# Second attention and feed-forward stage run as one pipeline over pairs of token tiles

**Profile.** One profiled execution on the slowest core, in us unless ns is written; L12 is line 12 of the kernel. 1 busy time (PEld: TensorE's weight loads), 2 busy tenths in 40 slices (PEclk: granted clock), 3 DMA queues, 4 the chain that ended last, 5 costly groups with the idle time before them and its releaser, 6 DMA issues.

```text
span 352.3 us, 8257 instructions
## 1 busy us (share of the span) xinstructions
PE 264.8 (75%) x2762; PEld 223.2 (63%) x2762; DVE 259.0 (74%) x684; ACT 174.1 (49%) x383; POOL 179.5 (51%) x234
## 2 busy tenths in 40 slices
PE   5688578887787969959999999723754576587954
PEld 4587455665566948839999987422533355487854
DVE  5899769999998387524666755665766766999992
ACT  3668466666662051225666644403322236568761
POOL 2545727898875017187776705476755345430000
PEclk9989969999999566978999999955555559999998
DMA  7115300103101100012443451111110000000001
GB/s 250 52 32 197 159 2 4 60 3 87 31 0 33 32 1 0 0 32 67 107 106 96 98 72 40 37 30 40 45 30 22 16 2 0 2 1 31 17 31 45
DMA packets 14145, 16.78 MB, mean 48 GB/s; under 512 B 2288, under 2 KB 11504, under 8 KB 13984
## 3 DMA queue, kind: packets, MB, share of 16 engines
q1 hardware_dynamic: 11840, 11.72, 10.7%
q0 software_dynamic: 2272, 4.66, 6.1%
HBM read 11.72 MB, written 4.65 MB: 46 GB/s over the span
## 4 chain that ended last, share of the span: by engine, by line
DVE 39%; PE 22%; issue 19%; POOL 12%; DMA 4%; ACT 2%; DVEq 0%; SPq 0%; POOLq 0%; ACTq 0%
POOL arena_f L1766 5%; DVE arena_f L1232 5%; DVE xn L1164 4%; POOL arena_f L1774 4%; DVE rowmax L1222 4%; DVE arena_f L1608 3%; DMA arena_f<-xn_rows,ids 3%; DVE arena_f L1627 2%; PE ps L455 2%; DVE moments L1148 2%; POOL rstd L1676 2%; PE ps L578 2%; DVE arena_f L1598 2%; PE ps L442 2%; DVE xT_lo L1169 2%
## 5 line engine op out<-in xcount | busy, mean ns | idle before, releaser
L1766 POOL DMA_INDIRECT arena_f<-xn_rows,ids x39 | 37.1, 950 | 13.4 <-issue 13.4
L1774 POOL DMA_INDIRECT arena_f<-y_rows,slot_u x32 | 31.7, 992 | 20.1 <-DMA y_rows<-arena_f 11.4
L1676 POOL TENSOR_TENSOR rstd<-veps,minus_half 128x2 f32<-128x2 f32 x32 | 22.9, 715 | 29.9 <-DVE veps L1157 26.9
L1169 DVE TENSOR_TENSOR xT_lo<-ps,xT_hi 128x128 fp32r<-128x128 f32 (+1 forms) x63 | 21.5, 342 | 15.4 <-ACT xT_hi L974 7.1
L336 PE MATMUL ps<-xT_hi,w_hi 128*128 128x256 f32 x48 | 15.9, 332 | 13.1 <-issue 7.5
L1164 DVE TENSOR_SCALAR xn<-x,mv,rstd 128x128 f32<-128x128 f32 x32 | 16.1, 571 | 11.2 <-POOL rstd L1676 10.9
L629 PE MATMUL ps<-down_x,arena_f 128*128 x156 | 23.9, 275 | 0.1
L1427 DVE TENSOR_TENSOR arena_f<-arena_f,ps 128x176 f32<-128x176 f32 x39 | 13.2, 338 | 13.5 <-ACT arena_f L980 10.1
L909 ACT ACTIVATE arena_f<-arena_f 128x1024 f32<-128x1024 f32 x16 | 16.9, 1057 | 12.1 <-DVE arena_f L1232 12.1
L904 ACT COPY arena_f<-ps 128x512 f32<-128x512 f32 x32 | 17.4, 589 | 10.4 <-PE ps L455 10.4
L1222 DVE TENSOR_REDUCE rowmax<-ps 128x8 f32<-128x512 f32 x32 | 20.5, 682 | 1.4 <-PE ps L442 1.4
(11 more groups left out here) (204 smaller groups left out, 925.1 us busy)
## 6 DMA issues: line engine op xcount, KB each, us to landing
y_rows<-arena_f SPq DMA_DIRECT2D x39, 64.0 KB
arena_f<-in_moe SPq DMA_DIRECT2D x4, 496.0 KB, 3.9
down_x<-in_down SPq DMA_DIRECT2D x1, 1408.0 KB, 7.9
arena_f<-in_ctx SPq DMA_DIRECT2D x8, 128.0 KB, 2.3
xn_rows<-xn_all SPq DMA_DIRECT2D x4, 256.0 KB, 3.3
out<-x SPq DMA_DIRECT2D x8, 128.0 KB, 1.9
x<-in_x SPq DMA_DIRECT2D x1, 768.0 KB, 6.2
arena_f<-xn_rows,ids POOLq DMA_INDIRECT x39
```

What stands on the lines that cost most here:

```text
L1169: return dve.tensor_tensor(out, src, high.bitcast(F32), ALU.subtract).then_inc(S[done], 1)
L1676: pool.tensor_tensor(rstd[:, cols], veps[:, cols], minus_half[:], ALU.pow).then_inc(S[f"rstd{norm}"], 1)
L1766: pool.indirect_dma_start(xg[:, b % 4], None, xn_d, bass.IndirectOffsetOnAxis(ap=ids[:, b:b + 1], axis=0)).then_inc(S[f"xg_in{b % 4}"], 16)
L1774: pool.indirect_dma_start(y_g[:, j], None, y_d, bass.IndirectOffsetOnAxis(ap=slot_u[:, j:j + 1], axis=0)).then_inc(S[f"yg_in{g % 2}"], 16)
```

**Timings so far.**

| what | value |
|---|---|
| time, median of 3 runs | 352.67 us (352.36 to 361.74) |
| the profiled execution: its time / its span | 354.3 us / 352.3 us |
| busy share of the span: TensorE, VectorE, ScalarE, GpSimd | 75%, 74%, 49%, 51% |
| share of the chain that ended last: VectorE, TensorE, issue, GpSimd | 39%, 22%, 19%, 12% |
| statistics of pair 0 for the second attention done, root taken by GpSimd | 229.8 to 230.6 us |
| last knot computation before the feed-forward chain settles | 300.3 us |
| last add to x done, last store still to come | 350.0 us |

**Task.**

```python
x = x + L0_xattn(layernorm(x), ctx)      # 16 heads, unchanged
x = x + L0_ffn(layernorm(x))             # 8 experts, top 2, and a shared one, unchanged
x = x + L1_xattn(layernorm(x), ctx)
x = x + L1_ffn(layernorm(x))

def L1_xattn(q_in, c):                   # one head of width 128, one sequence at a time
    q = q_in @ Wq.T + bq; k = c @ Wk.T + bk; v = c @ Wv.T + bv
    return softmax(q @ k.T) @ v

def L1_ffn(x):
    h = round(256 * (x @ w1 + b1)) / 256           # width 512
    y = interp(h, 33 knots of exact gelu on -4..4) # piecewise linear
    y = round(256 * y) / 256
    return round(256 * (y @ w2 + b2)) / 256
```

**Modification.** The attention and the feed-forward of the second layer become one loop of steps r on each engine. In step r the attention works on pair r, the first half of the feed-forward (normalise, up product, knots) on pair r-1, the second half (gelu pair, interpolation, down product) on pair r-2, and the rounding and adding of the result on pair r-3. Both normalisations move to ScalarE as one activation per tile, with a scale and with a bias, -mean times the root, that GpSimd works out in two small operations. ScalarE loads the exp and gelu tables explicitly by activations of one element. TensorE gets three groups of six filler products. Buffers of the up and down results, of scores and of values are single where they were double; `y` takes the place of `base`, and `low` that of the expert weights.

```diff
-            for g in range(NPAIR - 2):
-                attend1(g, g % 2, g // 2)
...
-            for k in range(NITEM + 1):
-                if k + 3 < NITEM:
-                    ff_turn(k + 3)
-                if k + 2 < NITEM:
-                    ff_up(k + 2)
-                if k < NITEM:
-                    keep_warm(WARM_FF, 6)
-                if k >= 1:
-                    ff_down(k - 1)
+            q1_turn(0)
+            for r in range(NPAIR + 2):
+                a, up, down = r, r - 1, r - 2
+                if inside(up - 1, NPAIR):
+                    pe.wait_ge(S["n_ready"], up)
+                if inside(a, NPAIR):
+                    q1_proj(a)
+                    keep_warm(6, 2)
+                    scores1(a)
+                if inside(up, NPAIR):
+                    ff_turn(up)
+                    keep_warm(6, 2)
+                if inside(a, NPAIR):
+                    p1_turn(a)
+                if inside(up, NPAIR):
+                    ff_up(up)
+                if inside(a, NPAIR):
+                    values1(a)
+                if inside(a + 1, NPAIR):
+                    q1_turn(a + 1)
+                if inside(down - 1, NPAIR):
+                    pe.wait_ge(S["oq_ready"], down)
+                if inside(down, NPAIR):
+                    keep_warm(6, 1)
+                if inside(down, NPAIR):
+                    ff_down(down)
...
+            def normal(g, norm, to, ready):
+
+                act.wait_ge(S[f"rstd{norm}"], g + 1)
+                act.wait_ge(S[f"shift{norm}"], 2 * g + 2)
+                for i in range(2):
+                    t = 2 * g + i
+                    n = act.activation(to[:, i, :], x[:, t, :], ACT.Identity, scale=rstd[:, one(t)],
+                                       bias=shift[:, one(t)])
+                n.then_inc(S[ready], 1)
...
+            def load_table(f):
+
+                act.activation(spare[:, 0:1], quarter[0:1], f)
+
+
+            keep_y(NQ - 1)
+            load_table(ACT.Exp)
+            q1_normal(0)
+            for r in range(NPAIR + 3):
+                a, up, down = r, r - 1, r - 2
+                if inside(a, NPAIR):
+                    q1_high(a)
+                if inside(r - 3, NPAIR):
+                    ff_oq(r - 3)
+                if inside(down, NPAIR):
+                    ff_gelu(down)
+                if inside(a, NPAIR):
+                    q1_keep(a)
+                    if r >= 2:
+                        load_table(ACT.Exp)
+                if inside(up, NPAIR):
+                    ff_normal(up)
+                    ff_high(up)
+                if inside(a, NPAIR):
+                    exps1(a)
+                    keep_p1T(a)
+                    if r >= 1:
+                        load_table(ACT.Gelu)
+                if inside(a + 1, NPAIR):
+                    q1_normal(a + 1)
+                if inside(up, NPAIR):
+                    ff_n(up)
+                if inside(down, NPAIR):
+                    ff_yq(down)
...
+            add_shared(2)
+            for r in range(NPAIR + 3):
+                a, up, down = r, r - 1, r - 2
+                if inside(a, NPAIR):
+                    q1_low(a)
+                if r == 0:
+                    add_shared(3)
+                if inside(r - 3, NPAIR):
+                    ff_add(r - 3)
+                if inside(a + 1, NPAIR):
+                    combine(a + 1)
+                if inside(down, NPAIR):
+                    ff_diff(down)
+                if inside(a, NPAIR):
+                    diffs1(a)
+                if inside(down, NPAIR):
+                    ff_rise(down)
+                if inside(up, NPAIR):
+                    ff_low(up)
+                if inside(down, NPAIR):
+                    ff_y(down)
+                if inside(a, NPAIR):
+                    sums1(a)
+                    add_v(a)
+                if inside(up, NPAIR):
+                    ff_knots(up)
...
+                if norm >= 2:
+
+                    pool.tensor_scalar(shift[:, cols], mv[:, cols, 0], -1.0, 1.0, ALU.mult,
+                                       ALU.mult).then_inc(S[f"shift{norm}"], 1)
+                    hold(pool, f"rstd{norm}", g + 1)
+                    hold(pool, f"shift{norm}", 2 * g + 1)
+                    pool.tensor_tensor(shift[:, cols], shift[:, cols], rstd[:, cols],
+                                       ALU.mult).then_inc(S[f"shift{norm}"], 1)
...
+            gather_rows(0)
+            gather_rows(1)
+            rstds(0, 2)
+            gather_rows(2)
+            for g in range(NPAIR):
+                if g + 1 < NPAIR:
+                    rstds(g + 1, 2)
+                if g + 3 < NPAIR:
+                    gather_rows(g + 3)
+                rstds(g, 3)
```

More of the change, by code:

```diff
@@ L81 @@
 WARM_UP = 7
-WARM_FF = 4
 R_W8, R_POS, R_IOTA, R_ID = 0, 8, 136, 264
@@ L283, in two_layers @@
         n_, base_ = carve(arena_f, [2 * 1024] * 2)
-        low_, rise_, y_, yq_, oq_ = carve(arena_f[:, 7808:], [2 * 1024] * 4 + [2 * PW])
+        rise_, yq_, oq_ = carve(arena_f[:, 11904:], [2 * 1024] * 2 + [2 * PW])
+        low_ = down_x[:, 0:2 * 1024]
         n_i = n_.bitcast(I32).rearrange("p (s n) -> p s n", s=2)
@@ L292, in two_layers @@
         quarter = sb("quarter", [P, 1])
+        fT_hi_, fT_lo_ = carve(arena_r, [2 * PW, 2 * PW])
+        fT_hi = fT_hi_.rearrange("p (s n) -> p s n", s=2)
+        fT_lo = fT_lo_.rearrange("p (s n) -> p s n", s=2)
+        shift = sb("shift", [P, NT])
+        spare = sb("spare", [1, 2])
         ident = const[:, C_ID:C_ID + P]
@@ L702, in _, with keep_warm, q1_turn, q1_proj @@
                     up(n)
-            def q1_turn(g, s):
+            def keep_warm(n, bank):
+                for _ in range(n):
+                    pe.matmul(ps[:, bank, 0:PW], w_hi[:, 0:P], w_hi[:, 0:PW], start=True, stop=True)
+            def q1_turn(g):
                 pe.wait_ge(S["axn_ready"], g + 1)
-                if after(g, 1):
+                if g >= 1:
                     pe.wait_ge(S["axT_lo"], g)
+                    pe.wait_ge(S["apT_kept"], g)
                 for i in range(2):
-                    mm = pe.transpose(ps[:, 0, i * P:(i + 1) * P], xn[:, s, i, :], ident)
+                    mm = pe.transpose(ps[:, 0, i * P:(i + 1) * P], xn[:, g % 2, i, :], ident)
                 mm.then_inc(S["axT_done"], 1)
-            def q1_proj(g, s):
+            def q1_proj(g):
                 pe.wait_ge(S["axT_hi"], g + 1)
                 pe.wait_ge(S["axT_lo"], g + 1)
-                if after(g, 1):
+                if g >= 1:
                     pe.wait_ge(S["aq_kept"], g)
-                split3(pe, ps[:, 7, 0:PW], W_Q1, xT_hi[:, s], xT_lo[:, s]).then_inc(S["aq_done"], 1)
-            def scores1(g, s):
+                else:
+                    pe.wait_ge(S["sh_added"], 2)
+                split3(pe, ps[:, 7, 0:PW], W_Q1, xT_hi[:, g % 2], xT_lo[:, g % 2]).then_inc(S["aq_done"], 1)
+            def scores1(g):
                 pe.wait_ge(S["aq_kept"], g + 1)
-                if after(g, 2):
-                    pe.wait_ge(S["adiff"], g - 1)
+                if g >= 1:
+                    pe.wait_ge(S["adiff"], g)
                 for i in range(2):
@@ L745, in values1 @@
                 mm.then_inc(S["ao_done"], 1)
-            def keep_warm(n, bank):
-                for _ in range(n):
-                    pe.matmul(ps[:, bank, 0:PW], w_hi[:, 0:P], w_hi[:, 0:PW], start=True, stop=True)
[L753 to L764, removed]
@@ L788, in ff_turn @@
                     pe.wait_ge(S["fxT_lo"], k)
-                for i in range(nt):
-                    mm = pe.transpose(ps[:, 7, i * P:(i + 1) * P], xn[:, t // 2 % 2, t % 2 + i, :], ident)
+                else:
+                    pe.wait_ge(S["sh_added"], 3)
+                for i in range(2):
+                    mm = pe.transpose(ps[:, 4, i * P:(i + 1) * P], xn_all[:, 2 * k + i, :], ident)
                 mm.then_inc(S["fxT_done"], 1)
             def ff_up(k):
-                n = ITEMS[k][1] * P
@@ L795, in ff_up @@
                 pe.wait_ge(S["fxT_hi"], k + 1)
                 pe.wait_ge(S["fxT_lo"], k + 1)
-                if k >= 2:
-                    pe.wait_ge(S["n_ready"], k - 1)
+                if k >= 1:
+                    pe.wait_ge(S["n_ready"], k)
                 for c in range(FC):
[L800 to L803, removed]
+                    o = ps_[:, 1024 + c * PW:1024 + (c + 1) * PW]
+                    pe.matmul(o, bias_r[:, B_UP + c * P:B_UP + (c + 1) * P], ones_r[:], start=True, stop=False)
+                    mm = split3(pe, o, W_UP + c * P, fT_hi[:, k % 2], fT_lo[:, k % 2], first=False)
@@ L804, in ff_up @@
                 mm.then_inc(S["up_done"], 1)
             def ff_down(k):
-                nt = ITEMS[k][1]
-                n = nt * P
                 pe.wait_ge(S["yq_ready"], k + 1)
[L810 to L813, removed]
+                if k >= 1:
+                    pe.wait_ge(S["oq_ready"], k)
+                else:
```

(186 more changed lines are left out.)

80 lines of the change are left out of this document (22 added, 58 removed).

**Predicted.** ScalarE's ring was to set the step, above VectorE's floor of 343 us: from 230 us, about 22 us for steps 0 and 1, 80 for six full steps, 11 for step 8, 14 for step 9, giving 357 us, range 345 to 371.

**Outcome.** Slower: a run takes 5.8% more time than it did.

The changed kernel takes 373.3 us (median of 4 runs, 372.28 to 375.02) against 353.48 us before (median of 4, 352.36 to 361.74): slower by 5.8%, ratio 1.0577 with a 95% interval of 1.0508 to 1.0646. The profiled execution has a span of 370.6 us against 352.3.

A forecast was written before the change was run, and what follows sets the result against it.

The forecast's parts named there:

- VectorE's floor of 343 us: Whole kernel with VectorE full: about 10.6 us a step, 85 us for eight, plus filling and draining; not expected to be reached.
- ScalarE's ring: Fused full step: yq, TensorE's down product, then oq before the next gelu pair, in program order; about 13.4 us a step.
- 10.5 us of ScalarE's work and 2.9 us of waits: Full step: present work 6.7 us, normalising activations 1.2, two table loads; with down product, turns and semaphore gaps about 13.4 us.
- The one for the down product: ScalarE's wait in a full step: 2.2 us at the full clock, less 0.4 us filled by q1_high.
- The two for the turns: ScalarE's waits inside a full step for two turns, adding about 0.9 us.
- six full steps: The fused loop's steps between step 1 and step 8: 80 us, at about 13.4 us each.
- Step 8: Late step of the fused loop, after the six full steps: about 11 us.
- What follows: Step 9: tail of gelu, three VectorE operations, yq, down, oq, the last add and the store, about 14 us.
- The start: Steps 0 and 1, from pair 0's reciprocal root at 230 us: about 22 us, with GpSimd's gathers and two added operations.
- two loads of 1.28 us a step: Exp and gelu tables swapped in every full step, counted within ScalarE's 10.5 us of work.
- The rival named in the prediction: TensorE's clock stays at 0.50, up and down products double, about 3 us a step, near 378 us; slower by over 2% 0.40.
- the filler costs nothing: TensorE's filler products in the fused loop: said to cost nothing where TensorE waits anyhow.

**Why the prediction was wrong.**

**The outcome and its cause.** The fused kernel is 20.4 us slower (373.5 against 353.1 us, means of the runs), because each full step is a closed ring of in-order queues. ScalarE ends a step with `yq`, the rounding that feeds TensorE's down product. The rounding of that product on ScalarE (`oq`) and its add to x on VectorE both stand near the head of the next step's queues, ahead of work that doesn't need them. A full step is 14.5 us long while VectorE, ScalarE and TensorE are each busy for only 10.2 to 10.7 us of it. With nothing but this rounding and this add moved behind the exponentials and the interpolation, the kernel took 360.6 us: 12.9 of the 20.4 us are this one wait. With exp in place of gelu and no table loads besides, it took 356.0 us, 0.6% above the kernel before.

**The mechanism was right, the best estimate was not.** I said that VectorE's floor of 343 us would not be reached and that ScalarE's ring of `yq`, down product, `oq` and the gelu pair would set the step. The trace's chain through a full step is that ring, except in one of them, in which it goes from `oq` through VectorE's last add instead. The best estimate, 357 us, was little slower than before; the measured 373.3 us lay outside the range of 345 to 371.

**The step that failed: the waits in the ring were priced too low.** A full step was put at 13.4 us: 10.5 us of ScalarE's work and 2.9 us of waits. Its work measured 10.6 us. That agreement is partly luck. The four normalising activations were put at 0.3 us each, the price of an exponential of half the partitions, and take 0.48; the one-element activations that call the tables, 0.20 us each, were left out; the rest of ScalarE's work was put at 6.7 us a pair, about 1 us too much. The waits measured 3.7 to 4.4 us. The one for the down product was put at 1.8 us and took 2.1 in the five full steps that have it. The two for the turns (the transposes of the feed-forward input and of the exponentials) were put at 0.9 us together and took 1.3 to 1.6: the turns themselves ran at the lower clock in most steps, and so did TensorE's six fillers between them, which take 1.28 us where the ScalarE work beside them takes 1.0. The one for the up product wasn't in the sum at all and took 0.3 to 0.9 us in four of the six full steps. So six full steps took 87.1 us (253.1 to 340.2 us) where 80 were forecast.

**The drain was too short as well.** Step 8 was put at 11 us and took 13.3. In it the up product ran at 0.21 us a product, at the lower clock; with fillers that held the clock at 1.00 the same step took 11.9 us. What follows was put at 14 us and took 17.1: the down product of the pair before had been left out there (2.3 us), and the last down product ran at the lower clock, with a wait of 4.3 us where it is 2.1 in a full step. The start was right: 253.1 us where 252 was said. With 2.7 us between the span and the median time, these differences, 1.1, 7.1, 2.3, 3.1 and 2.7 us, make up the 16.3 us missed.

**Table loads are not an additive cost.** The prediction counted two loads of 1.28 us a step as ScalarE's work. Of the 12 loads between 253.1 and 353.5 us, seven are on the chain. But taking 19 us of loads and one-element activations out gave back 5.7 us, next to none of it in the steady steps, which stayed 14.5 us apart: VectorE's queue behind the last add is a second way round the ring, nearly as long. That the two edits together, the late rounding and the missing loads, gave back 17.5 us, about the sum of 12.9 and 5.7, says the same: the loads cost time in the first and last steps, and three of the four steady steps took 13.6 us with and without them.

**Fusion itself did gain, from a worse start.** The prediction set eight fused steps against the two stages of before. It didn't ask what the new steps would cost unfused. Run one after the other in the same order within the step they took 427.0 us (one run): 9.2 us a pair in attention, as before, and 13.5 us an item in the feed-forward, with VectorE busy for 5.7 of the 13.5. In the kernel before, an item took 5.6 us; there the turns ran three items and the up product two items ahead of the down product, with double buffers. Overlap brings 54 of those 73 us back. How the 73 us divide between the lost lead, the single buffers and the normalisations on ScalarE was not tested; what the trace shows are waits for the up and the down product, not work.

**The clock and the filler.** The rival named in the prediction, a clock that stays at 0.50 and 378 us, came about only in part: the granted clock is 0.64 in the first full step, 0.78 in one and 0.88 in the other four. In the step from 281.9 us it falls from 1.00 to 0.50 at about 289.5 us, behind two stretches in which TensorE waits, and is back at 293. The Trainium skill, TensorE: Matmul & The Clock Gate, section "Part 1: The HAM clock gate", has the throttled level as the default state that activity releases; this fall behind idle stretches agrees. With 18 more fillers a step in the waits the clock stayed at 1.00 and the kernel took 370.0 us, 3.5 less: it gained 5.6 us between the first `yq` and the seventh and lost 2.1 in the steps before. Without any filler it took 377.4, 3.9 more. So "the filler costs nothing" was nearly right as a whole, and the lower clock is a lesser part of the loss than the wait for the down product.

**What stays open.** With the late rounding a step is still 13.6 us, with 10.3 us of VectorE's work and a wait of 2.3 us for the values behind the up product. The one full step of the kernel with both edits in which the clock was 1.00 took 12.05 us, so more filler on top of the late rounding could gain up to about 1.5 us in such a step; that is an estimate, and it was not tried. Nor was exchanging the values and the up product in TensorE's queue, nor giving the feed-forward its lead and its double buffers back.

**What to carry to other kernels.**

Before fusing two stages, write down for each engine what its queue holds in one step and look for a result that leaves late in a step and is consumed early in the next: its way through the other engine is then added to the step, however idle the engines are. Two instructions moved 5 to 6 us later in a step of 14 were worth 12.9 us here, more than all the table loads (5.7 us). Compare the busy time of the fullest engine with the length of the step (10.7 of 14.4 us): what lies between them is waits, and in a sum of the step each wait needs its own row. Here the work was forecast well and the waits were not.

**What the runs showed of the hardware.**

A table load takes 1.28 us with no visible drain around it, also when it comes twice in about 5 us (287.13 and 292.20 us). In the step from 281.9 us the granted clock fell to 0.50 and came back within 3.5 us, though TensorE was busy for 10.3 of the 14.3 us; with 18 more short products a step in the waits it stayed at 1.00. The same product of the up projection starts every 0.12 us at 1.00 and every 0.21 us at 0.50. GpSimd's power of two values took 0.95 us on average in this kernel, 0.72 us before; why was not examined.
